# Weight tables of eight stages issued one block earlier, during the normalisation ahead of each stage

## What was changed

A table's buffer and its semaphore are made ahead of the normalisation, the normalisation's block issues the transfer on SyncE, and the stage that follows waits on the same semaphore for the same count. The stage no longer issues the table itself. The second transfer of the window attentions and of the routed stage stays where it was.

```diff
+    @contextmanager
+    def fetch(name, cols, source):
+
+        with nc.sbuf_tensor(f"c_{name}", [128, cols["_"][1]], F32) as tile:
+            def part(key, a=0, n=None, p0=0, p1=128):
+                at, w = cols[key]
+                n = w - a if n is None else n
+                return tile[p0:p1, at + a:at + a + n]
+            yield tile, part, nc.alloc_semaphore(f"{name}_loaded"), source
+
-    def layernorm(name, src, dst, base, gamma=None, beta=None):
+    def layernorm(name, src, dst, base, gamma=None, beta=None, ahead=None):
...
+            if ahead is not None:
+                @block.sync
+                def _(sp):
+                    tile, _, fetched, source = ahead
+                    sp.dma_start(tile[:, :], source).then_inc(fetched, 16)
+
...
-    def window_attention(b, res, y, base):
+    def window_attention(b, res, y, base, ahead):
...
-            ctile, part = load(ctx, name, SWIN)
+            ctile, part, loaded, _ = ahead
...
             @block.sync
             def _(sp):
-                sp.dma_start(ctile[:, :], dram["swin"][b]).then_inc(loaded, 16)
                 sp.dma_start(bias[:, 0, :], dram["rpb"][b]).then_inc(loaded, 16)
...
-    def mlp(b, res, y, base):
+    def mlp(b, res, y, base, ahead):
...
-            ctile, part = load(ctx, name, MLP)
+            ctile, part, loaded, _ = ahead
...
-            @block.sync
-            def _(sp):
-                sp.dma_start(ctile[:, :], dram["mlp"][b]).then_inc(loaded, 16)
...
             @block.sync
             def _(sp):
-                sp.dma_start(ctile[:, :], dram["routed"]).then_inc(loaded, 16)
                 sp.dma_start(route[:, :], dram["route"]).then_inc(loaded, 16)
...
-                layernorm(f"ln2_{b}", res, tmp, base, base("n2g", b, 1), base("n2b", b, 1))
-                mlp(b, res, tmp, base)
+                with fetch(f"mlp{b}", MLP, dram["mlp"][b]) as ahead:
+                    layernorm(f"ln2_{b}", res, tmp, base, base("n2g", b, 1), base("n2b", b, 1), ahead)
+                    mlp(b, res, tmp, base, ahead)
...
-            layernorm("ln_rt", res, tmp, base)
-            routed_mlp(res, tmp, base)
+            with fetch("rt", ROUTED, dram["routed"]) as ahead:
+                layernorm("ln_rt", res, tmp, base, ahead=ahead)
+                routed_mlp(res, tmp, base, ahead)
```

More of the change, by code:

```diff
@@ L289, in window_attention @@
             S, T, O, G = ps("S", [128, 2, 512]), ps("T", [128, 2, 512]), ps("O", [128, 2, 512]), ps("G", [128, 2, 512])
-            (loaded, masks_loaded, blank, ready, folded, staged, k_made, q_made, v_made, kexp_made, qm_made, vexp_made, scored,
+            (masks_loaded, blank, ready, folded, staged, k_made, q_made, v_made, kexp_made, qm_made, vexp_made, scored,
              biased, maxed, shifted, exped, turned, evacuated, weighed, o_out, logged, inverted, normed, projected, landed,
              added) = (
-                sem(n) for n in ("loaded", "masks_loaded", "blank", "ready", "folded", "staged", "k_made", "q_made", "v_made",
+                sem(n) for n in ("masks_loaded", "blank", "ready", "folded", "staged", "k_made", "q_made", "v_made",
                                  "kexp_made", "qm_made", "vexp_made", "scored", "biased", "maxed", "shifted", "exped",
@@ L624, in mlp @@
             O = ctx.enter_context(nc.psum_tensor(f"{name}_O", [128, 2, 512], F32))
-            loaded, staged, hidden, gelued, used, added = (
-                sem(n) for n in ("loaded", "staged", "hidden", "gelued", "used", "added"))
+            staged, hidden, gelued, used, added = (
+                sem(n) for n in ("staged", "hidden", "gelued", "used", "added"))
             block = ctx.enter_context(nc.Block())
-            @block.sync
-            def _(sp):
-                sp.dma_start(ctile[:, :], dram["mlp"][b]).then_inc(loaded, 16)
             @block.tensor
@@ L700, in _, with image_attention @@
                                                  op0=ALU.add, op1=ALU.add).then_inc(added, 1)
-    def image_attention(res, y, base):
+    def image_attention(res, y, base, ahead):
         name = "att"
@@ L711, in image_attention @@
             sem = lambda n: nc.alloc_semaphore(f"{name}_{n}")
-            ctile, part = load(ctx, name, ATT)
+            ctile, part, loaded, _ = ahead
             xt = sb("xt", [128, 2, KEY_TILES, 128])
@@ L730, in image_attention @@
             A = ps("A", [128, 512])
-            (loaded, blank, fixed, folded, folded_out, z_made, z_kept, t_made, t_kept, rated, maxed, tile_maxed, turned,
+            (blank, fixed, folded, folded_out, z_made, z_kept, t_made, t_kept, rated, maxed, tile_maxed, turned,
              q_made, scored, exped, weighed, u_out, joined, den_made, inverted, num_made, shared, added) = (
-                sem(n) for n in ("loaded", "blank", "fixed", "folded", "folded_out", "z_made", "z_kept", "t_made", "t_kept",
+                sem(n) for n in ("blank", "fixed", "folded", "folded_out", "z_made", "z_kept", "t_made", "t_kept",
                                  "rated", "maxed", "tile_maxed", "turned", "q_made", "scored", "exped", "weighed", "u_out", "joined",
@@ L771, in z_cols @@
                 return slice(g % BPI * QB, g % BPI * QB + QB)
-            @block.sync
-            def _(sp):
-                sp.dma_start(ctile[:, :], dram["att"]).then_inc(loaded, 16)
             @block.tensor
@@ L1417, in _, with time_mix @@
                     finish(CHUNKS - 1, 1, k)
-    def time_mix(y, z, base):
+    def time_mix(y, z, base, ahead):
         name = "mix"
@@ L1425, in time_mix @@
             sem = lambda n: nc.alloc_semaphore(f"{name}_{n}")
-            ctile, part = load(ctx, name, RWKV)
+            ctile, part, loaded, _ = ahead
             two = lambda n, w=STRIP: sb(n, [128, 2, w])
@@ L1433, in time_mix @@
             KP, VP, RP, OP = ps("KP", [128, 2, 512]), ps("VP", [128, 2, 512]), ps("RP", [128, 2, 512]), ps("OP", [128, 2, 512])
-            (loaded, set_up, k_made, v_made, r_made, k_out, v_out, gaps, exps, valued, scanned, weighted, summed, ready,
+            (set_up, k_made, v_made, r_made, k_out, v_out, gaps, exps, valued, scanned, weighted, summed, ready,
              made, added, step) = (
-                sem(n) for n in ("loaded", "set_up", "k_made", "v_made", "r_made", "k_out", "v_out", "gaps", "exps",
+                sem(n) for n in ("set_up", "k_made", "v_made", "r_made", "k_out", "v_out", "gaps", "exps",
                                  "valued", "scanned", "weighted", "summed", "ready", "made", "added", "step"))
             block = ctx.enter_context(nc.Block())
-            @block.sync
-            def _(sp):
-                sp.dma_start(ctile[:, :], dram["rwkv"]).then_inc(loaded, 16)
             @block.tensor
@@ L1590, in _, with channel_mix @@
                             add(img * STRIPS + i * 2 + u, u)
-    def channel_mix(res, y, z):
+    def channel_mix(res, y, z, ahead):
         name = "cmix"
@@ L1597, in channel_mix @@
             sem = lambda n: nc.alloc_semaphore(f"{name}_{n}")
-            ctile, part = load(ctx, name, RWKV_FFN)
+            ctile, part, loaded, _ = ahead
             ys = sb("ys", [128, 2, STRIP])
@@ L1607, in channel_mix @@
             O = ctx.enter_context(nc.psum_tensor("cmix_O", [128, 2, 512], F32))
-            loaded, staged, hidden, relued, square_d, square_p, used, r_made, sig_made, joined, step, done = (
-                sem(n) for n in ("loaded", "staged", "hidden", "relued", "square_d", "square_p", "used", "r_made",
+            staged, hidden, relued, square_d, square_p, used, r_made, sig_made, joined, step, done = (
+                sem(n) for n in ("staged", "hidden", "relued", "square_d", "square_p", "used", "r_made",
                                  "sig_made", "joined", "step", "done"))
             block = ctx.enter_context(nc.Block())
-            @block.sync
-            def _(sp):
-                sp.dma_start(ctile[:, :], dram["rwkv_ffn"]).then_inc(loaded, 16)
             @block.tensor
@@ L1717, in _, with routed_mlp @@
                 finish(CHUNKS - 1, 1)
-    def routed_mlp(res, y, base):
+    def routed_mlp(res, y, base, ahead):
         name = "rt"
@@ L1725, in routed_mlp @@
             sem = lambda n: nc.alloc_semaphore(f"{name}_{n}")
-            ctile, part = load(ctx, name, ROUTED)
+            ctile, part, loaded, _ = ahead
             route = sb("route", [1, 2 * CHUNKS], I32)
@@ L1733, in routed_mlp @@
             O = ps("O", [128, 2, 512])
-            loaded, staged, shared_made, weights, made, relued, out_made, added = (
-                sem(n) for n in ("loaded", "staged", "shared_made", "weights", "made", "relued", "out_made", "added"))
+            staged, shared_made, weights, made, relued, out_made, added = (
+                sem(n) for n in ("staged", "shared_made", "weights", "made", "relued", "out_made", "added"))
             block = ctx.enter_context(nc.Block())
@@ L1847, in steps @@
                     res, tmp = tmp, res
```

(26 more changed lines are left out.)

## The program it belongs to

```python
x = patch_embed(x)                                  # 4x4 patches, layer norm
for b in range(2):                                  # two Swin blocks, the second on a rolled image
    x = x + window_attention(layernorm(x), b)       # 7x7 windows, 8 heads, relative position bias
    x = x + gelu(layernorm(x) @ w1[b].T + b1[b]) @ w2[b].T + b2[b]      # 64 -> 256 -> 64
x = x + image_attention(layernorm(x))               # one head over 3136 tokens, Wq, Wk, Wv
x = x + experts(layernorm(x))                       # 8 experts, top of a gate, with a capacity
y = layernorm(x)
y = y + time_mix(layernorm(y) * g1 + b1)            # RWKV: k, v, r, a scan over tokens, Wo
x = x + y + channel_mix(layernorm(y) * g2 + b2)     # relu squared MLP, gated by a sigmoid
x = x + routed_mlp(layernorm(x))                    # 3 layers of 128, weights picked by route_id
```

## Where the time went without the edit

| | before |
|---|---|
| median of 3 runs | 5479.31 us |
| profiled execution, its own time | 5477.01 us |
| its span | 5475.2 us |
| TensorE matmul busy | 4754.3 us (87%) |
| VectorE busy | 3685.5 us (67%) |
| ScalarE busy | 2712.5 us (50%) |
| GpSimd busy | 1068.2 us (20%) |
| DMA packets | 2749, 22.45 MB |

### One profiled run, no edit

One profiled execution on the slowest core, in us unless ns is written; L12 is line 12 of the kernel. 1 busy time (PEld: TensorE's weight loads), 2 busy tenths in 40 slices (PEclk: granted clock), 3 DMA queues, 4 the chain that ended last, 5 costly groups with the idle time before them and its releaser, 6 DMA issues. The chain is left out here.

```text
span 5475.2 us, 137115 instructions
## 1 busy us (share of the span) xinstructions
PE 4754.3 (87%) x52928; PEld 2402.7 (44%) x52928; DVE 3685.5 (67%) x6313; ACT 2712.5 (50%) x4340; POOL 1068.2 (20%) x948
## 2 busy tenths in 40 slices
PE   8899898999888999999999998779999993224987
PEld 3677634777333444444444443334444431111333
DVE  7788637888445555555555552568888878888653
ACT  6566676666662333333333334434444472223565
POOL 0566412666110000000000000000000003332720
PEclk9999999999989999999999999879999996656999
DMA  0000000000000000000000000000000000000001
GB/s 15 6 4 4 3 2 9 4 4 4 2 2 1 1 1 1 1 1 1 1 1 1 1 1 1 2 16 0 0 0 0 0 0 2 0 0 0 2 17 47
DMA packets 2749, 22.45 MB, mean 4 GB/s; under 512 B 258, under 2 KB 1282, under 8 KB 1794
## 3 DMA queue, kind: packets, MB, share of 16 engines
q1 hardware_dynamic: 2306, 15.81, 0.8%
HBM read 9.39 MB, written 6.42 MB: 3 GB/s over the span
## 5 line engine op out<-in xcount | busy, mean ns | idle before, releaser
L998 DVE TENSOR_REDUCE att_stat<-att_P 128x1 f32<-128x448 f32 (+1 forms) x1400 | 808.2, 619 | 668.1 <-PE att_P L813 667.9
L919 ACT ACTIVATE att_probs<-att_S 128x896 f32<-128x896 f32 (+1 forms) x700 | 641.7, 917 | 1115.2 <-PE att_S L838 1115.2
L813 PE MATMUL att_P<-Y,att_zr 64*64 64x448 f32 x5488 | 695.8, 544 | 26.4 <-DVE att_stat L998 26.4
L851 PE MATMUL att_U<-att_probs,att_xt 64*64 64x448 f32 x5488 | 706.4, 537 | 0.3 <-ACT att_probs L919 0.3
L838 PE MATMUL att_S<-att_zq,Y 64*64 64x448 f32 x5488 | 691.3, 543 | 10.8 <-ACT att_probs L919 9.9
L492 POOL TENSOR_TENSOR wa_scores<-wa_scores,wa_stat 128x784 f32<-128x784 f32 x256 | 384.7, 1503 | 379.6 <-DVE wa_stat L580 379.6
L1286 PE MATMUL moe_H<-moe_ys,c_moe 64*128 64x392 f32 x2048 | 423.1, 504 | 0.0
L1295 PE MATMUL moe_O<-moe_g,c_moe 128*64 128x392 f32 x2048 | 393.3, 505 | 0.0
L813 PEld LDWEIGHTS att_P<-Y,att_zr 64*64 64x64 f32 x5488 | 243.2, 134 | 321.8 <-issue 288.4
L851 PEld LDWEIGHTS att_U<-att_probs,att_xt 64*64 64x64 f32 x5488 | 251.7, 133 | 282.5 <-issue 259.2
L1460 PE MATMUL mix_OP<-mix_mixed,c_mix 128*128 128x392 f32 x64 | 53.5, 940 | 361.9 <-DVEq L1570 361.9
(11 more groups left out here) (300 smaller groups left out, 7819.7 us busy)
## 6 DMA issues: line engine op xcount, KB each, us to landing
out<-X SPq DMA_DIRECT2D x1, 6272.0 KB, 16.2
c_rt<-in_routed SPq DMA_DIRECT2D x1, 2290.0 KB
c_moe<-in_moe SPq DMA_DIRECT2D x1, 2060.0 KB
Y<-in_patches SPq DMA_DIRECT2D x1, 1568.0 KB, 7.1
wa_kexp<-in_masks SPq DMA_DIRECT2D x1, 588.0 KB, 4.9
c_wa<-in_swin SPq DMA_DIRECT2D x2, 230.5 KB
c_base<-in_base SPq DMA_DIRECT2D x1, 456.0 KB, 3.2
wa_bias<-in_rpb SPq DMA_DIRECT2D x2, 196.0 KB
```

The lines of the kernel that those rows point to most:

```text
L813: mm = pe.matmul(rate_bank(n, s)[c:c + C], zr[half(s), j % 2, m * 128 + c:m * 128 + c + C], y[half(s), j * TOK + kg * QB:j * TOK + (kg + 1 ...
L851: mm = pe.matmul(U[half(s), c // C, 0:QB], xt[c:c + C, j % 2, kt, half(s)], probs[c:c + C, k % 3, s, :], start=(kt == 0), stop=(kt == KEY_ ...
L919: act.activation(probs[0:w, k % 3, :, :], S[0:w, :, 0:QB], ACT.Exp).then_inc(exped, 1)
L998: dve.tensor_reduce(stat[0:w, i % 2, s, kg:kg + 1], rate_bank(n, s)[0:w], AX, ALU.max).then_inc(maxed, 1)
```

## Forecast, written ahead of the run

The prediction took the wait for the table at each stage's start as the bound; savings summed to 18.9 us, less 2 us for table traffic, gave 17 us and 5462 us, range 5456 to 5470.

## Timing with the edit

About level: a run takes 0.45% less time than it did.

The changed kernel takes 5456.05 us (median of 6 runs, 5452.2 to 5458.28) against 5479.83 us for the kernel before beside it (5479.12 to 5482.1). The ratio is 0.9955 with a 95% interval of 0.9942 to 0.9968, that is 25 us, or 18 to 32 us, off 5479. The profiled execution took 5455.48 us with a span of 5453.7 us; the one of before took 5477.01 us, 2 us less than the fastest of those six.

The account below looks back on a forecast made before the run.

Parts of the forecast that it names:

- Each gap shrinks to what else must happen at the start: At the eight stage starts, moving the table transfers removes no work, so only other necessary start work remains in each gap.
- the sum of the terms: Over all eight stage starts, 4.0 + 2.0 + 2.3 + 2.8 + 6.4 + 1.4 = 18.9 us saved.
- The MLPs: At each MLP's start one copy with its handover, 0.6 us, remains: 2.0 us saved, 4.0 for two.
- channel mix: Channel mix has the same start as an MLP: 2.0 us saved.
- time mix: Time mix needs only its table at the start: 2.8 us saved.
- Image attention needs only the table, 2.3 us: At image attention's start nothing but the table is waited for: 2.3 us saved.
- The route list alone should take about the 2.4 us of the small tables: The routed stage still loads its route list, as a lone transfer about 2.4 us: 6.4 us saved.
- The window attentions gain 0.7 us each: Both still wait for their bias, gaining only the issue ahead of it and some bandwidth: 0.7 us each, 1.4 together.
- I take off 2 us for table traffic beside the normalisations: Table traffic beside the normalisations' first instructions costs 2 us, lowering the 18.9 us gain to 17 us.
- The way to end slower: Transfers delay normalisations' instruction fetch or operands by full landing time: 27 us lost against 18.9 gained, 5487 us; slower 0.03.

## Looking back

### Why the prediction was right in direction and too small

The forecast was 17 us less, 5462 us, with a range of 5456 to 5470; the medians differ by 23.8 us, and the ratio gives 25 us.

**The main cause.** The kernel is faster because eight stages no longer begin with a wait for their weight table. From stage start to the first operation that needs the table, the eight gaps sum to 29.3 us before and 9.7 us after: 19.6 us gained, of the 23.8 us between the medians (5479.83 and 5456.05 us). The largest single piece is the routed stage, 8.84 us down to 1.40 us. Moved alone, that one table made the kernel 7 us faster (ratio 0.9987, 0.9977 to 0.9996). Moving image attention's table alone gave 7.7 us (3 to 13), and moving all the others gave 16 us (9 to 23).

The Trainium skill, "DMA: Bandwidth & Descriptors", section "Rules for kernel authors", advises to issue a transfer early, compute, and wait on its semaphore late, so that the fixed setup cost overlaps. The traces agree: an MLP's first matmul came 2.60 us after the issue of its 193.5 KB, and now comes 0.62 us after the stage's start.

**The second cause, which the prediction had no term for.** Image attention begins with TensorE at 1.2 GHz, because it idled at the end of the normalisation. Before, the clock stayed there for 41.0 us (in both traces of the kernel before and in the one with only the routed table moved); in the changed kernel for 27.3 us, in both of its traces and in the one with this stage's table moved alone. The stage is 5.6 us shorter: 1.1 us is the wait, 4.0 us came while the one kernel ran at 2.4 GHz and the other still at 1.2, and 0.5 us at the stage's end. Waits and this clock term make 23.6 us, and the medians differ by 23.8 us, but that close a match is in part luck: the two traces they are read from differ by 21.5 us, since shorter gains and losses with the clock in other stages take 2 us back. The interval of the whole change, 18 to 32 us, holds 19.6 us too, so the clock term rests on the traces and not on the total.

That the half clock costs this much was shown with this stage's table left in its own block. With all the other tables early, the stretch was 13.7 us in the profiled run: the wait was the old one (2.57 us against 2.47), and the stage took 7.65 us less. With no table moved, nine matmuls of no use put in the gap cut the stretch to 10.2 us in the profiled run, and the stage took 6.5 us less although its first useful matmul came 3.05 us later.

What decides when the clock returns is open. With all tables early but this one, the six runs split in two groups 12 us apart; the nine matmuls gave such a split too, 3 quick runs and 7 slower ones, 9 us apart, and the median of all ten was 3 us above the kernel before, no clear difference. The early table is therefore not the switch itself. It goes with the shorter stretch in each of the three traces that have it. The seven executions of the change have a mean clock of 0.938 to 0.939, where those of the kernel before have 0.934 to 0.937; this fits, but of the 35 us less at 1.2 GHz between the two first traces only some 14 to 16 lie in image attention. Why the early table goes with the shorter stretch was not tried.

The Trainium skill, "TensorE: Matmul & The Clock Gate", section "What's actually happening", says that the gate follows how busy the engine has been, that the point of return varies from run to run of one kernel, and that the cost of the ramp is under 1% of a typical span. Here the clock was at 2.4 GHz to the end of the normalisation, in which TensorE was busy over 9 us of each 10, and it fell in the 5.0 us in which TensorE then had no matmul. The two traces of each kernel gave the same stretch (41.0 and 41.0 us, 27.3 and 27.3 us), and a variation between runs of one kernel shows only in their mean clocks. The 4.0 us are 0.07% of the kernel, but a sixth of what this change gave.

**The steps of the prediction, one by one.**

- "Each gap shrinks to what else must happen at the start" was right for the waits, and the sum of the terms, 18.9 us, was close to the measured 19.6 us. Part of that is luck: image attention was 1.2 us too high, the routed stage 1.0 us and the second window attention 0.9 us too low. The MLPs (2.0 us each, measured 1.98 and 1.99), channel mix (2.0, measured 1.95) and time mix (2.8, measured 2.60) were well sized as gaps.
- The sum holds waits alone, with nothing for the granted clock behind a gap. This failed, and it is the largest miss: image attention gained 4.0 us more while one kernel was at 2.4 GHz and the other at 1.2.
- "Image attention needs only the table, 2.3 us" failed. The stage also clears buffers on GpSimd until 1.23 us after its start, and VectorE waits for that: 1.12 us were gained. The timeline of before has these memsets in the shadow of the transfer, from 1615.31 to 1616.54 us.
- "The route list alone should take about the 2.4 us of the small tables" was too long: 0.2 KB were in use 1.40 us after their issue (1.58 us in the second trace), so 7.44 us were gained instead of 6.4. The tables of 193.5 to 257 KB took 2.5 to 3.1 us; that the difference is for their bytes was not tested.
- "The window attentions gain 0.7 us each" was 0.86 and 1.61 us at the gap. The second had three transfers at once before, one of them 588 KB. Whether this reached the end can't be read: the first of these stages varies by 3 us between executions of one code.
- "I take off 2 us for table traffic beside the normalisations" failed as a mechanism. With the 2,290 KB running beside it, the normalisation took what it took before, to 0.01 us, and its first copies and matmuls had the same durations. The 0.9 us that this normalisation lost in the changed kernel go with four matmuls at 1.2 GHz, 2.65 us instead of 1.58.
- The way to end slower, 27 us given back by transfers that delay the normalisations, did not occur, for the same reason. It was given little because "the rows show no such coupling"; they show no transfer beside a normalisation at all, so they could not have shown it.

The range was too narrow at its lower end: it left 6 us below the forecast, taken up by the 2 us that the transfers did not cost and the 4.0 us of clock.

### What to carry to other kernels

Price a removed wait by what ends second in that place, from the timeline of the stage's first microseconds: a copy, a memset or a smaller transfer hides under the wait and stays. Then look at the granted clock behind the gap: where TensorE is at 1.2 GHz and the engines take turns, the clock's return can lie 14 us or more apart between two versions of a kernel whose work there is the same. Here 13.7 us of it were worth 4.0 us and 27.3 us were worth 7.65 us, so widen the range for it. Where runs fall in groups, one trace shows only its own group. Don't charge a transfer for running beside compute unless a row shows a cost, and don't take rows without such a transfer for a sign that there is none.

### What the runs showed of the hardware

- Around the start of image attention, TensorE was at 1.2 GHz for 41.0, 27.3, 13.7 or, with nine matmuls more in the gap, 10.2 us, on otherwise the same work; in the stretches of 41.0 and 27.3 us it was busy 6.7 to 7.6 us of each 10 us. With the wait unchanged, 27.3 us less at 1.2 GHz shortened the stage by 7.65 us. Two of the kernels showed two groups of execution times, about 9 and 12 us apart, that go with the mean granted clock (0.938 against 0.935 to 0.936, 0.939 to 0.940 against 0.936).
- A transfer of 0.2 KB issued alone by SyncE was in use 1.40 us after its issue (1.41 us with the routed table moved alone, 1.58 us in a second trace of the changed kernel). The Trainium skill, "DMA: Bandwidth & Descriptors", section "Anatomy of one DMA", has about 2.0 us as the fixed cost of a transfer that GpSimd issues; this one, issued by SyncE, took less.
- 2,290 KB written into the core's memory beside a normalisation that keeps TensorE, VectorE and ScalarE at work changed no duration there that could be read: VectorE's copies of 128x392 took 0.57 us at the median with and without it, and the block was as long as without, to 0.01 us.
